# Last projection inside the second attention's programs, first rows of the first attention loaded by the dense part

**Profile.** How to read it: one execution, slowest core, us unless ns; L and a number is a source line. 1 busy time by engine, 2 the same in 40 slices (tenths; PEclk the granted TensorE clock), 3 DMA queues, 4 the chain that set the end, 5 groups by cost and what they waited for, 6 DMA issues and landing times. The chain is left out here.

```text
span 1348.0 us, 22473 instructions
## 1 busy us (share of the span) xinstructions
PE 1190.9 (88%) x7552; PEld 853.3 (63%) x7552; DVE 901.1 (67%) x2317; ACT 747.6 (55%) x1699; POOL 542.4 (40%) x567
## 2 busy tenths in 40 slices
PE   4897839999999889887699999999999999999968
PEld 3775724444444477676576777777767776776668
DVE  7867449889998344544577766667677666677534
ACT  2566204677777524545566665666666656666532
POOL 2434233444441100617056555455555554555300
PEclk9898757899999897898899999999999999999979
DMA  6770085455440184121201111101011111110083
GB/s 190 141 142 28 28 109 65 59 79 80 59 58 25 57 242 134 32 84 47 90 17 40 44 44 44 44 17 56 18 43 44 44 44 44 29 32 17 17 274 117
DMA packets 112434, 93.55 MB, mean 69 GB/s; under 512 B 49664, under 2 KB 102208, under 8 KB 110528
## 3 DMA queue, kind: packets, MB, share of 16 engines
q1 hardware_dynamic: 112320, 92.11, 29.5%
HBM read 53.02 MB, written 30.67 MB: 62 GB/s over the span
## 5 line engine op out<-in xcount | busy, mean ns | idle before, releaser
L988 POOL TENSOR_SCALAR a_p<-a_p,a_rl 128x128 f32<-128x128 f32 (+7 forms) x256 | 215.7, 844 | 307.8 <-DVE a_rl L930 307.7
L971 ACT ACTIVATE a_p<-psum,a_nm 128x128 f32<-128x128 f32 (+7 forms) x256 | 189.4, 740 | 56.9 <-DVE a_nm L924 55.3
L1485 ACT ACTIVATE a_pt<-psum 128x512 f32<-128x512 f32 (+3 forms) x384 | 167.6, 493 | 72.9 <-PE psum L1345 70.3
L1027 PE MATMUL psum<-ident,a_p 128*128 128x128 f32 x1152 | 175.6, 279 | 13.8 <-DVE a_pt L957 13.8
L957 DVE COPY a_pt<-psum 128x512 f32<-128x512 f32 (+1 forms) x192 | 114.4, 596 | 101.4 <-PE psum L1027 100.6
L955 ACT ACTIVATE a_pt<-psum 128x256 f32<-128x256 f32 (+2 forms) x192 | 87.4, 455 | 156.7 <-PE psum L1027 156.7
L1027 PEld LDWEIGHTS psum<-ident,a_p 128*128 128x128 f32 x1152 | 127.1, 140 | 62.7 <-issue 48.0
L1054 PE MATMUL psum<-a_pt,v 128*64 128x256 f32 (+1 forms) x1280 | 159.4, 370 | 2.3 <-ACT a_ot L1068 2.3
L1335 PE MATMUL psum<-a_op_k,a_op_q 64*128 64x512 f32 (+3 forms) x384 | 135.1, 448 | 23.7 <-DVE a_op_k L1451 22.6
L1345 PE MATMUL psum<-a_op_q,a_op_k 64*128 64x512 f32 (+3 forms) x384 | 127.4, 411 | 8.5 <-ACT a_pt L1485 7.0
L1345 PEld LDWEIGHTS psum<-a_op_q,a_op_k 64*128 64x128 f32 x384 | 62.4, 191 | 102.1 <-ACT a_pt L1485 83.3
(11 more groups left out here) (363 smaller groups left out, 2901.1 us busy)
## 6 DMA issues: line engine op xcount, KB each, us to landing
ot_d<-a_ot SPq DMA_DIRECT2D x16, 512.0 KB, 2.6
o_ot<-ot_d SPq DMA_DIRECT2D x8, 1024.0 KB, 9.5
a_swap<-w_p SPq DMA_DIRECT2D x60, 128.0 KB, 2.3
a_raw_q<-qk_d SPq DMA_DIRECT2D x48, 128.0 KB, 4.4
room<-qk_d SPq DMA_DIRECT2D x48, 128.0 KB, 7.6
w<-wf_d SPq DMA_DIRECT2D x15, 384.0 KB, 3.4
qk_d<-d_stage_h SPq DMA_DIRECT2D x64, 64.0 KB, 2.1
qk_d<-d_stage_l SPq DMA_DIRECT2D x64, 64.0 KB, 2.1
```

The costliest lines, as they stand in the source:

```text
L971: e.activation(s.p[:, t % NPB, 0:(i + 1) * P], C.score[t % 2][:, 0:(i + 1) * P], ACT.Exp, scale=-1.0, bias=s.nm[:, k:k + 1], accum_out=s.l ...
L988: e.tensor_scalar(s.p[:, t % NPB, 0:(i + 1) * P], s.p[:, t % NPB, 0:(i + 1) * P], s.rl[:, k:k + 1], 1.0, ALU.mult, ALU.mult).then_inc(s.no ...
L1027: ins = e.transpose(C.turn[par][:, (k - k0) * P:(k - k0 + 1) * P], s.p[:, tt % NPB, k * P:(k + 1) * P], C.ident[:, :])
L1485: e.activation(pt[:, k // G0 % NPT, hd, off:HALF], bank_b("score", g, k)[:, off:HALF], ACT.Exp, scale=-1.0).then_inc(exped, 1)
```

**Timings so far.**

| what | value |
|---|---|
| time before, median of 3 runs | 1346.92 us (1346.57 to 1350.95) |
| the profiled execution's own time | 1349.82 us |
| its span in the trace | 1348.0 us |
| PE busy | 1190.9 us (88%), 7552 matmuls |
| PEld, the weight loads beside it | 853.3 us (63%) |
| DVE busy | 901.1 us (67%) |
| ACT busy | 747.6 us (55%) |
| POOL busy | 542.4 us (40%) |
| mean granted TensorE clock | 0.938 of full speed |

**Computes.**

```python
x = L0_attn_x
xn = _layernorm(x, axis=-1)
x = x + _L0_attn_ref(xn, Wq, Wk, Wv, Wp, bp) + _L0_ffn_ref(xn, W_fc, W_proj)
xn = _layernorm(x, axis=-1)
x = x + _L1_attn_ref(xn, wq_a, ..., wo) + _L1_ffn_ref(xn, w1, w2, w3)

def _L0_attn_ref(x, Wq, Wk, Wv, Wp, bp):          # 16 heads of 16
    Q = (x @ Wq.T).reshape(b, h, t, d)            # the reshape mixes tokens into heads
    K = (x @ Wk.T).reshape(b, h, t, d)
    V = (x @ Wv.T).reshape(b, h, t, d)
    scores = jnp.where(causal, -jnp.inf, jnp.einsum('bhqd,bhkd->bhqk', Q, K))
    ctx = jnp.einsum('bhqk,bhkd->bhqd', softmax(scores / sqrt(d)), V)
    return ctx.transpose(0, 2, 1, 3).reshape(b, t, e) @ Wp.T + bp

def _L1_attn_ref(...):                            # 16 heads, latent of 64, rotary part of 64
    ...
    attn = jax.nn.softmax(scores, axis=-1)
    x = jnp.einsum('bhst,btc->bhsc', attn, kv)
    x = jnp.einsum('bhsc,hdc->bhsd', x, out_absorb)
    return x.transpose(0, 2, 1, 3).reshape(b, s, NH * VH) @ wo.T
```

**Change tried.** Two parts share one piece of room, two tiles `rows_q` and `rows_k` of 128 x 2048 float32 that now live for the whole layer.

First, `dense0` clears these tiles on GpSimd, between the squarings of the feed-forward part, and loads the first group's rows into them ahead of its stores of the accumulated rows. `attend0` starts with the casts of group 0, the keys on VectorE and the queries on ScalarE, and its queue begins with the rows of group 1, then the values of groups 0 and 1. Tiles that `dense0`, `fuse1`, the dense parts of layer 1 and `attend1` had of their own (quantised weights, bias, statistics, fused weights, x, cosines and sines, attention output) become views of the two.

Second, `output1` is no longer a stage. Its steps are called from the programs of `attend1`: loads of the first units when half the groups are stored, the split of the weights and of units 0 to 5 in slots of the last iteration, four of the sixteen multiplications in the first slots of its drain, and the rest behind it. Its tiles are views of tiles that the attention no longer reads by then, and each multiplied pair of row tiles has a PSUM bank of its own.

```diff
+        wb_fc, wb_pr, neg = (a.bitcast(BF16).rearrange("p (n g) -> p n g", g=GRP)
+                             for a in (raw[0][:, 0:half], raw[0][:, half:2 * half], raw[1][:, 0:half]))
+        cleared = ph.sem("cleared")
...
+                e.wait_ge(cleared, 2)
+                for s in stored:
+                    e.wait_ge(s, 16 * 2 * 2 * (P // D0))
+                load_rows(e, qk_d, 0, raw, raw_in)
...
@@ -537,6 +548,8 @@
                 for s in v_stored:
                     e.wait_ge(s, 16 * B)
                 e.wait_ge(out, 16 * B * (NT // 2))
+                for sem in raw_in:
+                    e.wait_ge(sem, ROW_LOADS * 16)
 
...
                     e.tensor_tensor(h[:, N % RING, :], r[:, N % RING, :], r[:, N % RING, :], ALU.mult).then_inc(squared, 1)
+                    if N == N_F - 2:
+                        e.wait_ge(fc.made, 1)
+                        e.wait_ge(pr.made, 1)
+                        e.wait_ge(biased, B * NT)
+                        for m in range(2):
+                            e.memset(raw[m][:, :], -float(m)).then_inc(cleared, 1)
 
...
+RM = 48
+ROW_LOADS = 6
...
+def load_rows(e, qk_d, g, raw, landed):
+
+    for m, parts in ((0, (0, 1, 0)), (1, (0, 0, 1))):
+        for blk in range(2):
+            for rep, part_ in enumerate(parts):
+                r0 = 64 * blk + D0 * rep
+                e.dma_start(raw[m][r0:r0 + D0, :].rearrange("p (j t) -> p j t", t=TOK_B),
+                            qk_d[part_, m, 2 * g + blk]).then_inc(landed[m], 16)
+
+
+def attend0(nc, C, qk_d, v_d, ot, m_d, N, sources, rows_in):
     with Phase(nc, "a0") as ph:
-        RM = 48
-        raw = [ph.sb("raw_q", [P, H0, TOK_B]), N.room]
+        raw = [a[:, :].rearrange("p (j t) -> p j t", t=TOK_B) for a in rows_in]
 
 
         ops = [[ph.sb(f"op_{n}{u}", [P, 2, T], F32R) for n in "qk"] for u in range(3)]
...
-                e.wait_ge(cleared, 2)
-                load(0)
                 load(1)
+                load_v(0)
+                load_v(1)
                 maxima(0, 0)
                 for g in range(NG0):
                     maxima(g, 1)
                     if g + 2 < NG0:
                         load(g + 2)
+                        load_v(g + 2)
                     if g in (2, 3):
...
                                     base=0, pattern=[[0, G0], [1, P]], channel_multiplier=-1).then_inc(masked, 1)
 
 
-                e.memset(raw[0][:, :, :], 0.0).then_inc(cleared, 1)
                 for u in range(3):
                     e.memset(v[u][:, :, :, :], 1.0).then_inc(v_cleared, 1)
-                reorder(0)
                 reorder(1)
                 for g in range(NG0):
...
 
-                e.wait_ge(cleared, 2)
                 for g in ITERATIONS:
...
 
-                e.memset(raw[1][:, :, :], -1.0).then_inc(cleared, 1)
-                e.wait_ge(landed[1], 96)
                 e.tensor_copy(ops[0][1][:, :, :].rearrange("p a (t j) -> p (a t) j", j=H0),
                               raw[1][:, :, :].rearrange("p j t -> p t j")).then_inc(ordered, 1)
                 for g in ITERATIONS:
...
                     e.activation(oraw[:, c, :], pv_bank[:, :], ACT.Copy).then_inc(o_out, 1)
 
+                e.activation(ops[0][0][:, :, :].rearrange("p a (t j) -> p (a t) j", j=H0),
+                             raw[0][:, :, :].rearrange("p j t -> p t j"), ACT.Copy).then_inc(ordered, 1)
                 for g in ITERATIONS:
                     a, b = g + 1 < NG0, 0 <= g < NG0
...
+class Named:
+    pass
+
+
+def output1(ph, C, W, s, lifted, qhi, qlo, ot_d, ot_out, ot, acc_d, out_d, wo, stage, highs, lows):
+
+
+    o = Named()
+    x = [W.wof, ot[:, :, :].rearrange("p u (t m) -> p (u t) m", m=E)]
+    wo_h, wo_l = (a[:, :, :].rearrange("p k t -> p (k t)").rearrange("p (g m) -> p g m", g=NG1) for a in wo)
+    stage, highs, lows = ([a.rearrange("p (g t) -> p g t", g=NG1 // 2) for a in tiles] for tiles in (stage, highs, lows))
+    units = [(b, n, half) for b in range(B) for n in range(NT // 2) for half in range(2)]
+    banks = [C.banks[k] for k in (7, 0, 1, 2, 3, 4, 5, 6)]
+    came = [ph.sem(f"came{k}") for k in range(len(stage))]
+    x_came = [ph.sem(f"x_came{b}") for b in range(B)]
+    w_high, w_low, high, low, used, added, out = (ph.sem(n) for n in ("w_high", "w_low", "high", "low", "used", "added", "out"))
+    NG, half_units = B * NG1, B * NG1 // 2 * s.core.UG
+    pairs = len(units) // 2
+
+    def heads_of(half):
+        return slice(half * NG1 // 2, (half + 1) * NG1 // 2)
+
+    def pair_of(p):
+        b, n, _ = units[2 * p]
+        return b, slice(2 * n, 2 * n + 2)
+
+    def load_x(e, b):
+        if b == 0:
+            e.wait_ge(w_low, 2)
+        else:
+            for u in range(2):
+                e.wait_ge(ot_out[u], 16 * (NG // 2))
+        e.dma_start(x[b][:, :, :], acc_d[b].rearrange("(t p) m -> p t m", p=P)).then_inc(x_came[b], 16)
+
+    def load(e, u):
+        b, n, half = units[u]
+        k = u % len(stage)
+        if u >= len(stage):
+            e.wait_ge(low, u - len(stage) + 1)
+        heads = ot_d[b * NG1 + half * NG1 // 2:b * NG1 + (half + 1) * NG1 // 2].rearrange("g p t -> p g t")
+        e.dma_start(stage[k], heads[:, :, 2 * n * P:(2 * n + 2) * P]).then_inc(came[k], 16)
+
+    def store(e, p):
+        b, t = pair_of(p)
+        e.wait_ge(added, p + 1)
+        e.dma_start(out_d[b].rearrange("(t p) m -> p t m", p=P)[:, t], x[b][:, t, :]).then_inc(out, 16)
+
+    def finish(e):
+        e.wait_ge(out, 16 * pairs)
+
+    def round_w(e, half):
+        e.wait_ge(lifted, (NG1 - 1) * 4)
+        e.activation(wo_h[:, heads_of(half), :], W.wof[:, heads_of(half), :], ACT.Copy).then_inc(w_high, 1)
+
+    def keep_w(e, half):
+        e.wait_ge(w_high, half + 1)
+        e.tensor_tensor(wo_l[:, heads_of(half), :], W.wof[:, heads_of(half), :],
+                        wo_h[:, heads_of(half), :].bitcast(F32), ALU.subtract).then_inc(w_low, 1)
+
+    def free(e, u):
+        if u >= len(highs):
+            e.wait_ge(used, 2 * ((u - len(highs)) // 2 + 1))
+        elif u < 2:
+            e.wait_ge(s.scored, (NG - 1) * s.core.SG)
+        else:
+            e.wait_ge(lifted, (NG - 1) * 4)
+
+    def round_unit(e, u):
+        k = u % len(stage)
+        e.wait_ge(came[k], 16 * (u // len(stage) + 1))
+        free(e, u)
+        e.activation(highs[u % len(highs)], stage[k], ACT.Copy).then_inc(high, 1)
+
+    def keep_unit(e, u):
+        e.wait_ge(high, u + 1)
+        free(e, u)
+        e.tensor_tensor(lows[u % len(lows)], stage[u % len(stage)], highs[u % len(highs)].bitcast(F32),
+                        ALU.subtract).then_inc(low, 1)
+
+    def multiply(e, p, i):
+        e.wait_ge(w_low, 2)
+        e.wait_ge(low, 2 * p + 2)
+        if p == 0:
+            e.wait_ge(qhi, (NG - 1) * 6)
+            e.wait_ge(qlo, (NG - 1) * 6)
+        elif p <= 4:
+            e.wait_ge(s.exped, NG * s.core.SG - (p <= 2))
+        elif p == 5:
+            e.wait_ge(s.ev_dve, half_units)
+        elif p == 6:
+            e.wait_ge(s.ev_act, half_units)
+        else:
+            e.wait_ge(s.o_out, NG * NQC)
+        q = slice(i * P, (i + 1) * P)
+        products = three_products([(highs[u % len(highs)][:, g, q], lows[u % len(lows)][:, g, q],
+                                    wo_h[:, units[u][2] * NG1 // 2 + g, :], wo_l[:, units[u][2] * NG1 // 2 + g, :])
+                                   for u in (2 * p, 2 * p + 1) for g in range(NG1 // 2)])
+        accumulate(e, banks[p][:, i * E:(i + 1) * E], products).then_inc(used, 1)
+
+    def add(e, p):
+        b, t = pair_of(p)
+        if p % (NT // 2) == 0:
+            e.wait_ge(x_came[b], 16)
+        e.wait_ge(used, 2 * p + 2)
+        total = x[b][:, t, :].rearrange("p t m -> p (t m)")
+        e.tensor_tensor(total, banks[p][:, :], total, ALU.add).then_inc(added, 1)
+
+    o.load_x, o.load, o.store, o.finish, o.round_w, o.keep_w = load_x, load, store, finish, round_w, keep_w
+    o.round_unit, o.keep_unit, o.multiply, o.add, o.units, o.pairs = round_unit, keep_unit, multiply, add, len(units), pairs
+    return o
+
+
+def attend1(nc, C, W, w_p, rows_in, wf_d, rows_cos, rows_sin, ql, q_first, keys, v, ot_d, acc_d, out_d):
     NG = B * NG1
     core = Core(G1, NG)
     assert core.SG == PREP
...
+        highs, lows = ([q_first[hd][part] for hd in range(2)] + [ql[1][part][:, k, :] for k in range(KE)] for part in range(2))
+        o = output1(ph, C, W, s, lifted, qhi, qlo, ot_d, ot_out, ot, acc_d, out_d, ql[0], stage, highs, lows)
 
...
+
+        G = core.SG
+        ROUND_W, ROUND = {G + 1: 0, G + 3: 1}, {G + 5: 0, G + 7: 1, G + 12: 2, G + 13: 3, 2 * G + 4: 4, 2 * G + 5: 5}
+        KEEP_W, KEEP = {G + 2: 0, G + 4: 1}, {G + 6: 0, G + 8: 1, G + 13: 2, G + 14: 3, 2 * G + 5: 4, 2 * G + 6: 5}
+        MULTIPLY = {2 * G: (0, 0), 2 * G + 1: (0, 1), 2 * G + 2: (1, 0), 2 * G + 3: (1, 1)}
...
                     store(n * 2 - 1, 1)
+                    if n == NG1 // 2 + 1:
+                        for u in range(2):
```

(85 more changed lines are left out.)

109 lines of the change are left out of this document (11 added, 98 removed).

**Predicted.** It took TensorE's idle time at two seams, both on the path that sets the end, as the bound. First seam 10, less 1.5 for clearing, plus 14 at the second: 22.5 us saved, so 1324.5 us, within 1315 to 1335 us.

**After the run.** New time over old: 0.9834, so faster.

The changed kernel takes 1329.32 us (median of 4 runs, 1325.73 to 1335.50) against 1348.93 us of the kernel before (1346.57 to 1353.35); the ratio is 0.9834, with a 95% interval of 0.9805 to 0.9863. That is faster by 1.4% to 2.0%. The profiled execution took 1328.96 us, its span is 1327.2 us, 20.8 us less than before.

What follows compares the result with a forecast made beforehand.

Steps and rivals of the forecast that it cites:

- First seam, head start: Before the first attention's first scores: with tiles already filled, scores follow one cast after 171.7, at about 174.5, 16 us earlier.
- First seam, what remains of it: Of the 16 us, 10 us kept: the second batch of scores needs the maxima, leaving at about 197, 8 us earlier.
- Clearing on GpSimd inside the dense part: Clearing two row tiles, 1.8 us each, moves to GpSimd inside the dense part and costs perhaps 1.5 us.
- Second seam: Before the output projection: 12.34 us idle, 1.5 us low clock, 2 us drain idle filled, less 2 us roundings; net 14 us.
- The way to a slower kernel: Projection units come late, TensorE works in pieces, 384 matmuls at 0.21 instead of 0.12 us; some 35 us more, 1359 us.

**Why the prediction was right, and where a step of it was not.**

**The outcome and its main cause.** The prediction said 1324.5 us, 22.5 less than before. The kernel took 1329.32 us; the measured ratio of 0.9834 is 22.4 us of 1348.93, and the traces differ by 20.8. The kernel is faster because TensorE, the engine that ends last, no longer stands idle at two seams: its idle stretch ahead of the output projection went from 12.34 us to none above 1.05 us, and the one ahead of the first attention's first scores from 22.65 to 8.07 us. With the projection merged alone, the trace is 13.3 us shorter from the last iteration on, and the kernel took 1337.76 us (ratio 0.9893, 0.9849 to 0.9936). With the early rows alone it took 1333.75 us (ratio 0.987, 0.9824 to 0.9915), and its trace gains 7.1 us behind the dense part. In the changed kernel the same two readings are 13.3 and, net of the dense part's 0.9 us, 6.6. The ratio of the early rows alone says more than their trace: its execution was the slowest of four, at a mean granted clock of 0.936, and the other three were 5.2 to 5.5 us shorter at 0.945 or 0.946. So the split of the first seam's gain below is that of single executions.

**First seam, head start: right, with two small misses that cancel.** It was to be 16 us, the first scores following a cast of 2 to 3 us that starts at 171.7, at 174.5. They came at 174.78, 15.5 us earlier than before. The cast that TensorE waits for, that of the queries on ScalarE, started sooner, at 170.48, and took 4.25 us; the one on VectorE takes 2.73.

**First seam, what remains of it: the size came near by luck, the step failed.** The prediction took 6 us off the 16, because the row maxima, which travel through memory, were to leave at 197 and come back too late for the second batch of scores. They left at 192.37, as the eight loads of values took 12.11 us in the queue where two sets of four had taken 8.40 and 8.96. The lead, by how much an instruction starts earlier than in the kernel before, was 15.5 us before and after the first batch of scores: the queue cost nothing. What took the lead is the granted clock. It was low (1.2 GHz) for 51.2 us behind the dense part in both kernels, until 221.7 before and 220.8 after, so the work that was pulled forward ran at 0.50. Between 206.3 and 220.8 TensorE was busy for 14.30 of 14.50 us, a 512-column score took 671 ns instead of 455, and 4.6 us of the lead were gone. In the first attention's last group the clock fell at the same point of the program in both, for 3.4 us before and 20.5 us after: 5.6 us more. Two low stretches of 3.4 us that the kernel before has between the two places, from 283.2 and from 402.6, are not there in the changed one, and the lead grew by 3.2 us. The sum had no term for any of this in the first seam, and a term of 6 us for what cost nothing.

That the clock takes these microseconds is shown by the durations and the full busy time. Why it stays low so long is open: a low stretch of 20.5 or 30.7 us in the last group stood in three traces of kernels that load the rows early and have no matmuls added, and one of 3.4 us in the two that load them late. Early rows alone don't bring it: with matmuls added before the first scores, rows loaded early too, the last group came 10.6 us later than before and ran at 1.00 throughout. With matmuls added before each score of the last group the low stretch was 75.1 us, so more load of this kind doesn't lift it. The Trainium skill, TensorE: Matmul & The Clock Gate, section "What's actually happening", says that "the default state is throttled, and activity releases the throttle". The traces here agree for the twelve dense matmuls put ahead of the first scores, behind which the clock rose to 1.00 at 173.0; they don't for the first attention, where with the matmuls added in its last group TensorE was busy for 72.12 of 75.10 us at 0.50. Here the measurement decides. The same page, section "Seeing it yourself", warns that recorded clock events can't be trusted alone; in this case the matmuls' own durations (455 and 671 ns) go with the record.

**Clearing on GpSimd inside the dense part: too dear.** It was put at 1.5 us. The two clearings took 1.81 and 1.80 us, but the dense part ended 0.9 us earlier than before, and 0.9 to 4.1 us earlier in all six kernels that clear there, against 1.9 us in the one that doesn't. No cost can be read.

**Second seam: right in sum and near in each part.** The terms were 12.3 us of idle time, 1.5 us of low clock, 2 us of idle time in the drain filled, less 2 us for eight roundings and their remainders among the last slots; net 14. Measured: TensorE's idle time from the last softmax to its end (the gaps between its matmuls in the trace, summed) fell from 14.68 to 1.05 us, the clock no longer fell (0.50 for 13.7 us from 1286.7 before), and the slots of the last iteration lost 2.6 us. Before, the 384 matmuls took 47.95 us from their first start to their last end, where 0.12 us each would be 46.1, so the low clock had cost about 1.9 us. The net is 13.3 us in the changed kernel, and 13.3 or 13.4 in the traces of the four others that have the projection merged in the same way, whatever their first attention does. With preparation and first multiplications moved behind the last slots the 2.6 us came back, but TensorE stood idle for 6.13 us and began at the low clock, and the seam gave only 6.3 us.

**The way to a slower kernel** was a projection in pieces at the low clock, for units that come late. They came in time: from 1290 to 1324 TensorE was busy for 33.55 of 34.00 us at 1.00.

**What to carry to other kernels.**

Where one stage ends in a read-back and the next begins with loads, count TensorE's idle stretch from its last matmul to its next, and move loads, casts and the first pieces of work into the other stage's slots; this gave 13.3 us at a seam where the clock was high on both sides. Where the stage behind the seam starts at the low clock, price the head start at that clock: 14.6 us pulled forward were worth about 7 in the traces here. Compare the granted clocks of several executions before a lead read from one trace is taken for the kernel's: here two executions of one kernel differed by 5.5 us. Preparation placed among busy slots costs something too (2.6 us here), and is still worth it where the engine would otherwise wait for it (6.13 us).

**What the runs showed of the hardware.**

The granted clock was 0.50 for 51.2 us behind the dense part in the traces of five kernels (before, changed, each part alone, preparation moved). The stretch began between 166.5 and 170.5, and TensorE stood idle for the first 5 or the first 20 us of it. In the kernel with matmuls added in the last group, where this seam is that of the changed kernel, it was 54.6 us; there a cast of 16 columns on VectorE took 3.57 us instead of 0.17, and TensorE stood idle for 3.35 us. With twelve matmuls put ahead of the first scores and one before each of them, it was 6.8 us, then 3.4 us of full clock, then 51.2 or 64.9 us low. Busy time alone doesn't tell which clock one has.

A full-height matmul between two half-height ones is dear. Scores use 64 rows, and two of them on the two halves start together; this is the kernel before:

```profile
216.50 0.69 PE L1345 MATMUL psum<-a_op_q,a_op_k 64*128 64x384 f32 x1
...
216.50 1.00 PE L1335 MATMUL psum<-a_op_k,a_op_q 64*128 64x384 f32 x2
```

With a 128-row matmul of 128 columns put in before each, the score followed the filler by 0.40 us at the low clock and 0.26 at the high one, and the next filler a score of 128 columns by 0.40 and 0.25, where I had reckoned with 0.11 at the low clock for the filler. The Trainium skill, TensorEngine Tiling (Array Packing), section "Key Properties", says that changing the tiling mode drains TensorE, and that different tiles can load weights and multiply in parallel; the pairs that start together agree with the second, and the 0.40 us between filler and score fit the first, which no trace shows by itself.
